# Ranks summed over all chosen tiles, the root's eps and shift on ScalarE, and other queue places around the steps' ends

## The chip, the cores and the metric

One core of a Trainium2 chip runs the kernel. The time is device microseconds (us) of one execution; three executions of the kernel before gave 303.28 (median), 303.23 and 304.65. Engines are TensorE (PE in rows; PEld its weight loads), VectorE (DVE), ScalarE (ACT), GpSimd (POOL) and SyncE (SP, which issues most of the DMAs).

## The reference

A transformer layer in two halves on x of 8 x 256 x 128 in float32 (2048 tokens, 16 tiles of 128):

```python
x = x + tanh(g_xattn) * xattn(layernorm(x), ctx)   # 16 heads of 8, 64 keys, top 32 of a row's scores kept
x = x + tanh(g_ffn) * moe(layernorm(x))            # 8 experts, 128 -> 512 -> 128, top 1
# xattn: scores = Q K^T / sqrt(8); softmax over the 32 largest; times V; @ Wo.T + bo
# moe:   e = argmax(softmax(x @ w_router)); weight p_e; relu(x @ w1[e] + b1[e]) @ w2[e] + b2[e]
```

## The kernel before

Every engine has a list of instructions written out by hand, and semaphores between them. The work goes in steps, one for each tile k of 128 tokens. A step of tile k finds its top 32; the same step does the softmax, values and output projection of tile k-1 (`att`) and the routing of tile k-2 (`rou`).

*Top 32.* Scores are split in two halves of 32 keys. Max and min of the halves make `pairs` (128 x 1024), worked on in two sides of 512. For each side VectorE finds the first eight (`find`, line 819), marks them (`mark`, 827), GpSimd takes them out (`take_out`, `rest`, 474), and VectorE finds the next eight in `rest`. GpSimd then subtracts the row maximum (`less_max`, `z_sb`, 466). TensorE counts what was dropped (lines 1198 to 1200), ScalarE squares it, and VectorE branches on it (`check_ties`) in the next step, ahead of its second search. TensorE waits for this with the tile's transposes.

*Own values and layernorm.* After the output projection ScalarE makes x1 with its sum, the mean and the squares' sum (`own_values`, 630 to 636); GpSimd makes the reciprocal root and the shift in three operations (`rsqrt_second`, 426 to 431), and ScalarE the normalised rows (`normalise_own`, 599).

*Routing.* TensorE forms the logits, VectorE the chosen expert as a 0/1 row of 8 (`chosen`, 919). TensorE's `rank` (1172 to 1174) counts the tokens ahead of each one: in its own tile with the triangular matrix `before`, and in earlier tiles with `seen`, a running sum per chunk that GpSimd adds to at the start of `scatter` (441). VectorE makes the slot (857), ScalarE writes slot and share (`slot_and_share`, 641, 643), and GpSimd scatters the tile's rows by slot to HBM (446). Tiles 0 to 9 are chunk 0, 10 to 15 are chunk 1. After a chunk's last tile VectorE plans blocks of 128 rows, each for one expert (`dispatch`).

*Expert units.* Chunk 0 has 17 units, chunk 1 has 13. A unit loads 128 rows and an expert's weights (578 KB), does transposes, `unit_hidden` with relu on ScalarE (568), products (1137), a bias, and GpSimd adds its rows to `out` (`place`, 455). `BESIDE` puts 3, 3 and 2 units beside steps 13, 14 and 15, and 4, 4 and 1 in the drain, in which `a` is tile 15 and `r` tile 14. The 13 units of chunk 1 follow. SyncE loads their rows and weights (340, 333); each load first reads the block's number into a register (`block_of`, 290). The first three row loads are on ScalarE's queue (707).

*Filler.* `keep_warm` puts matmuls of 128 x 512 (1063) between TensorE's work, of no use to the result.

Of the kernel before, what the change touches and what calls it, by code (L numbers as in the profile page):

```python
# [100 lines left out]
def build(nc, t):  # L101
    ctx = ExitStack()
    with ctx:
# [73 lines left out]
        rstd2 = sb("rstd2", [P, 3])  # L177
# [15 lines left out]
        seen = sb("seen", [P, CHUNKS, E_N], BF16)  # L193
# [52 lines left out]
        mean2, st2, var2, rsq2, r2 = sem("mean2"), sem("st2"), sem("var2"), sem("rsq2"), sem("r2")  # L246
# [4 lines left out]
        seen_zero, seen_ready, slot_ready, blocks_ready = sem("seen_zero"), sem("seen_ready"), sem("slot_ready"), sem("blocks_ready")  # L251
# [51 lines left out]
        def _(sp):  # L303
# [23 lines left out]
            def load_weights(u):  # L327
# [3 lines left out]
                blk = block_of(sp, u)  # L331
# [4 lines left out]
            def load_rows(u):  # L336
# [3 lines left out]
                sp.dma_start(xs_ring[:, u.row_slot, :], t["xs"][u.chunk][bass.ds(block_of(sp, u) * P, P), :]  # L340
                             ).then_inc(xs_in[u.row_slot], 16)
# [36 lines left out]
            for u in last[AHEAD[1]:]:  # L378
                load_rows(u)
                load_weights(u)  # L380
# [4 lines left out]
        def _(pool):  # L385
            nc.gpsimd.memset(half_neg[:], -0.5).then_inc(consts_set, 1)
            nc.gpsimd.memset(ones_col[:], 1.0).then_inc(consts_set, 1)
            nc.gpsimd.memset(ones_bf[:], 1.0).then_inc(consts_set, 1)
            nc.gpsimd.memset(removed_weight[:], DROPPED / REMOVED).then_inc(consts_set, 1)
            nc.gpsimd.memset(less_dropped[:], -float(DROPPED)).then_inc(consts_set, 1)  # L390
            nc.gpsimd.memset(seen[:], 0.0).then_inc(seen_zero, 1)
# [4 lines left out]
            pool.wait_ge(consts_set, 5)  # L396
# [26 lines left out]
            def rsqrt_second(k):  # L423
                pool.wait_ge(st2, k + 1)
                pool.nop(nofuse=True)
                nc.gpsimd.tensor_scalar(rstd2[:, 2:3], var_sum[:], 1.0 / D, EPS, ALU.mult, ALU.add).then_inc(var2, 1)
                pool.wait_ge(var2, k + 1)
                nc.gpsimd.tensor_tensor(rstd2[:, 0:1], rstd2[:, 2:3], half_neg[:], ALU.pow).then_inc(rsq2, 1)
                pool.wait_ge(rsq2, k + 1)
                pool.nop(nofuse=True)  # L430
                nc.gpsimd.tensor_scalar(rstd2[:, 1:2], less_mean[:], rstd2[:, 0:1], None, ALU.mult).then_inc(r2, 1)

            def scatter(k):
# [3 lines left out]
                if k == 0:  # L437
                    pool.wait_ge(seen_zero, 1)
# [82 lines left out]
        def _(act):  # L521
# [3 lines left out]
            act.wait_ge(consts_set, 1)  # L525
# [101 lines left out]
            def own_values(k):  # L627
# [8 lines left out]
                nc.scalar.activation(off_mean[:], x1[:, k, :], ACT.Square, bias=less_mean[:], accum_out=var_sum[:]).then_inc(st2, 1)  # L636
# [21 lines left out]
            def step(k):  # L658
# [753 lines left out]
```

## Time and profile before

| | us |
|---|---|
| median of three runs (lowest, highest) | 303.28 (303.23, 304.65) |
| profiled execution, its own time | 302.28 |
| its span | 300.5 |
| TensorE busy | 266.4 (89%) |
| VectorE busy | 226.4 (75%) |
| GpSimd busy | 177.2 (59%) |
| ScalarE busy | 151.2 (50%) |

The share of an engine is over the whole span. A row of the trace gives the start in us from the span's start, the duration in us, engine, line, operation, tiles written and read, partitions x elements, and how many instructions it merges. In brackets stands how long the engine was idle before it and who released it ("issue": nothing that the profile shows). Matmuls overlap, so their starts tell more than their durations.

### The profile page before, as it was taken

How to read it: one execution, taken by the hardware profiler on the slowest of the kernel's cores; microseconds unless marked ns; L12 is line 12 of the kernel's file. 1: busy time of each engine (PE TensorE's matmuls, PEld its weight loads, DVE VectorE, ACT ScalarE, POOL GpSimd, SP SyncE). 2: the span in 40 equal slices, each digit the busy share in tenths (PEclk: the TensorE clock that was granted, in tenths of full speed). 3: DMA queues.
4: the chain of work that ended last, by engine and by line, in shares of the span. 5: the costliest groups of instructions: out<-in, count | busy, mean ns of one | idle time of the engine just before them, and what ended most of it. 6: DMA issues, size and time to landing. Idle time of an engine off the chain costs nothing.

```text
span 300.5 us, 7215 instructions
## 1 busy us (share of the span) xinstructions
PE 266.4 (89%) x1891; PEld 193.1 (64%) x1912; DVE 226.4 (75%) x1452; ACT 151.2 (50%) x477; POOL 177.2 (59%) x188
## 2 busy tenths in 40 slices
PE   6798999899999999999999989997968998689980
PEld 2363655657565674756657465986867887679980
DVE  4998999799999999999999998896866125223320
ACT  2435458436445444554434344775652756346650
POOL 4385443657557475655647454559585533877864
PEclk9679999999999999999999999999795999989996
DMA  6999500000000000000000057874871601899950
GB/s 205 350 402 368 184 11 12 10 12 10 19 2 19 13 9 21 1 19 8 13 11 12 10 187 245 248 187 88 245 244 12 180 21 16 248 314 261 279 130 0
DMA packets 20064, 34.75 MB, mean 116 GB/s; under 512 B 4401, under 2 KB 13361, under 8 KB 20017
## 3 DMA queue, kind: packets, MB, share of 16 engines
q1 hardware_dynamic: 14320, 31.51, 32.1%
q0 software_dynamic: 4832, 2.13, 4.8%
q10 hardware_dynamic: 864, 0.59, 0.7%
q8 instruction: 15, 0.25, 0.3%
q14 instruction: 33, 0.26, 0.3%
HBM read 21.60 MB, written 13.53 MB: 117 GB/s over the span
## 4 chain that ended last, share of the span: by engine, by line
DVE 41%; PE 25%; issue 15%; ACT 7%; POOL 5%; DMA 3%; DVEq 2%; ACTq 1%; POOLq 1%; SPq 1%
DVE ranks L819 24%; DVE drop L968 3%; PE ps_yx L1137 3%; PE ps_p L1063 3%; PE ps_h L1131 3%; PE ps_att L1219 2%; ACT h_t L568 2%; DVE row_max L814 2%; DVE top_mark L827 2%; PE ps_s L1131 2%; PE ps_s L1137 2%; DMA x_all<-in_x 2%; POOL rest L474 2%; PE ps_p L1189 1%; DMA xs_ring<-xs 1%
## 5 line engine op out<-in xcount | busy, mean ns | idle before, releaser
L1063 PE MATMUL ps_p<-warm_bf 128*128 128x512 bf16 x322 | 77.4, 379 | 1.2 <-issue 0.6
L455 POOL DMA_INDIRECT out<-y_sb,xs_ring x30 | 48.1, 1603 | 15.4 <-issue 12.1
L819 DVE MAX8 ranks<-rest 128x8 f32<-128x32 f32 x512 | 50.5, 175 | 7.3 <-POOL rest L474 7.0
L819 DVE MAX8 ranks<-pairs 128x8 f32<-128x32 f32 x512 | 50.6, 175 | 6.6 <-issue 6.3
L1063 PEld LDWEIGHTS ps_p<-warm_bf 128*128 128x128 bf16 x336 | 31.2, 98 | 31.6 <-issue 1.7
L474 POOL TENSOR_TENSOR rest<-pairs,top_mark 128x512 f32<-128x512 f32 x32 | 39.2, 1225 | 18.1 <-DVE top_mark L827 18.1
L466 POOL TENSOR_TENSOR z_sb<-s_sb,row_max 128x1024 f32<-128x1024 f32 x16 | 30.4, 1902 | 13.4 <-DVE chosen L919 13.4
L441 POOL TENSOR_TENSOR seen<-seen,chosen 128x8 bf16<-128x8 bf16 x16 | 15.2, 947 | 30.3 <-DVE slot_terms L857 30.3
L446 POOL DMA_INDIRECT xs<-rows,slot_now x16 | 17.4, 1088 | 24.5 <-ACT rows L643 24.5
L1219 PEld LDWEIGHTS ps_att<-vb,p_t 128*128 128x128 f32 x256 | 30.5, 192 | 1.3
L1219 PE MATMUL ps_att<-vb,p_t 128*128 128x18 f32 x256 | 29.9, 260 | 0.0
L568 ACT ACTIVATE h_t<-ps_h,w_ring 128x128 f32<-128x128 f32 x76 | 21.7, 370 | 12.5 <-PE ps_h L1131 9.0
L1189 PE MATMUL ps_p<-const,z_sb 128*128 128x128 f32 x128 | 23.9, 281 | 3.0 <-DVEq L851 3.0
L827 DVE SCALAR_TENSOR_TENSOR top_mark<-pairs,ranks 128x512 bf16<-128x512 f32 x32 | 24.0, 750 | 1.1
L1189 PEld LDWEIGHTS ps_p<-const,z_sb 128*128 128x128 f32 x128 | 18.1, 141 | 8.0 <-DVEq L851 4.8
L1190 PE MATMUL ps_p<-drop_id,drop 128*128 128x128 bf16 x128 | 22.7, 219 | 0.0
L606 ACT ACTIVATE p_t<-ps_p 128x1024 f32<-128x1024 f32 x16 | 16.3, 1020 | 11.9 <-PE ps_p L1190 11.9
L1137 PE MATMUL ps_yx<-w_ring,h_t 128*128 128x128 f32 x128 | 19.0, 295 | 3.5 <-ACT h_t L568 2.6
L1131 PE MATMUL ps_h<-xs_t,w_ring 128*128 128x128 f32 x152 | 21.3, 285 | 0.8 <-ACT xs_t L555 0.5
L1131 PEld LDWEIGHTS ps_h<-xs_t,w_ring 128*128 128x128 f32 x152 | 19.3, 199 | 1.7 <-issue 1.7
L1104 PE MATMUL ps_s<-kb,q_t 64*128 64x256 f32 x128 | 19.2, 420 | 0.5 <-ACT q_t L546 0.5
L968 DVE SCALAR_TENSOR_TENSOR drop<-s_sb,limit 128x1024 bf16<-128x1024 f32 x16 | 19.5, 1217 | 0.0
(162 smaller groups left out, 515.9 us busy)
## 6 DMA issues: line engine op xcount, KB each, us to landing
w_ring<-in_w SPq DMA_DIRECT2D x30, 578.0 KB, 5.0
xs<-blank SPq DMA_DIRECT2D x1, 5200.0 KB, 16.0
xs<-blank SPq DMA_DIRECT2D x1, 3120.0 KB, 24.6
xs_ring<-xs SPq DMA_DIRECT2D x27, 65.0 KB, 3.0
out<-x SPq DMA_DIRECT2D x16, 64.0 KB, 1.5
xs<-blank SPq DMA_DIRECT2D x2, 455.0 KB, 20.4
x_all<-in_x SPq DMA_DIRECT2D x1, 768.0 KB, 6.2
out<-y_sb,xs_ring POOLq DMA_INDIRECT x30, 5.4
```

The costliest lines, as they stand in the source:

```text
L455: nc.gpsimd.indirect_dma_start(t["out"], bass.IndirectOffsetOnAxis(xs_ring[:, u.row_slot, PLACE:PLACE + 1].bitcast(U32), 0), y_sb[:, u.tur ...
L466: nc.gpsimd.tensor_tensor(z_sb[:, par].rearrange("p j (h n) -> p (j h) n", h=2), s_sb[:, par], row_max[:, par].unsqueeze(2).to_broadcast([ ...
L474: nc.gpsimd.tensor_tensor(rest[:, rows, :], pairs[:, par, rows, :], top_mark[:, rows, :], ALU.subtract).then_inc(removed, 1)
L568: last = nc.scalar.activation(h_t[:, u.par, c, :], bank[:, c, :], ACT.Relu, bias=w_ring[:, u.slot, 2 * F + c:2 * F + c + 1])
L819: last = nc.vector.max(ranks[:, g, 8 * r:8 * r + 8], src[:, g, :])
L827: nc.vector.scalar_tensor_tensor(top_mark[:, rows, :], pairs[:, k % 2, rows, :], 0.0, ranks[:, rows, 7:8].to_broadcast([P, HEADS, HN]), AL ...
L968: nc.vector.scalar_tensor_tensor(drop[:, k % 2], s_sb[:, k % 2], 0.0, limit[:].unsqueeze(2).to_broadcast([P, HEADS, N]), ALU.add, ALU.is_l ...
L1063: nc.tensor.matmul(bank, warm_bf[:, 0:P], warm_bf[:], start=True, stop=True)
L1131: last = nc.tensor.matmul(bank[:, c, :], w_ring[:, u.slot, c * P:c * P + P], rows_t, start=True, stop=True)
L1137: last = nc.tensor.matmul(y, h_t[:, u.par, c, :], w_ring[:, u.slot, F + c * D:F + c * D + D], start=(c == 0), stop=end and c == FC - 1)
L1189: nc.tensor.matmul(ps_p[:, j, :], z_sb[:, par, j, :], ident, start=True, stop=False, is_transpose=True)
L1219: last = nc.tensor.matmul(ps_pv[:, j, :], p_t[:, j, :], vb[:, k // 2, j, :], start=True, stop=True)
```

## The change

- `rank` adds up `chosen` of all earlier tiles of the chunk instead of multiplying `seen` once; `seen` and its semaphores are gone. For tile 9 these are 21 matmuls instead of 5, for tile 2 four instead of three.
- `own_values` on ScalarE makes variance plus eps, `normalise_own` the shift; GpSimd keeps the power.
- GpSimd's `step` has at most one placement between the two takings-out and the others behind `less_max`, ahead of the scatter.
- On ScalarE, `negate` and `slot_and_share` go ahead of `own_values` in a step. In the drain the last tile's chain is ahead of copy and relu, and `slot_and_share(r)` is behind `own_values(a)`. The three row loads alternate with relus.
- On VectorE's drain `slots(a)` is ahead of `own_share(a)`, and one bias is later. SyncE reads a block's number once for rows and weights.

```diff
 def rsqrt_second(k):
     pool.wait_ge(st2, k + 1)
+    if k >= 1:
+        pool.wait_ge(xn2_ready, k)
     pool.nop(nofuse=True)
-    nc.gpsimd.tensor_scalar(rstd2[:, 2:3], var_sum[:], 1.0 / D, EPS, ALU.mult, ALU.add).then_inc(var2, 1)
-    pool.wait_ge(var2, k + 1)
-    nc.gpsimd.tensor_tensor(rstd2[:, 0:1], rstd2[:, 2:3], half_neg[:], ALU.pow).then_inc(rsq2, 1)
-    pool.wait_ge(rsq2, k + 1)
-    pool.nop(nofuse=True)
-    nc.gpsimd.tensor_scalar(rstd2[:, 1:2], less_mean[:], rstd2[:, 0:1], None, ALU.mult).then_inc(r2, 1)
+    nc.gpsimd.tensor_tensor(rstd2[:], var_eps[:], half_neg[:], ALU.pow).then_inc(r2, 1)
 def scatter(k):
-    pool.wait_ge(rank_read, k + 1)
-    nc.gpsimd.tensor_tensor(seen[:, ch, :], seen[:, ch, :], chosen[:, k, :], ALU.add).then_inc(seen_ready, 1)
     pool.wait_ge(slot_ready, k + 1)
 def step(k):                                   # GpSimd
-    left = beside(k - 1)[2:]
+    left = beside(k - 1)[1:]
     take_out(k, 0)
-    if len(left) >= 1:
-        place(left[0])
+    for u in left[:1]:
+        place(u)
     take_out(k, 1)
     less_max(k)
...
-    u = beside(k)
-    if len(u) >= 1:
-        place(u[0])
+    for u in left[1:] + beside(k)[:1]:
+        place(u)
     if has(k, 2):
         scatter(k - 2)
     if has(k, 1):
         rsqrt_second(k - 1)
-    if len(u) >= 2:
-        place(u[1])
 def normalise_own(k):                          # ScalarE
     act.wait_ge(r2, k + 1)
-    nc.scalar.activation(rows[:, k, 0:D], x1[:, k, :], ACT.Identity,
-                         scale=rstd2[:, 0:1], bias=rstd2[:, 1:2]).then_inc(xn2_ready, 1)
+    nc.scalar.activation(shift2[:], less_mean[:], ACT.Copy, scale=rstd2[:]).then_inc(shifted, 1)
+    act.wait_ge(shifted, k + 1)
+    nc.scalar.activation(rows[:, k, 0:D], x1[:, k, :], ACT.Identity, scale=rstd2[:], bias=shift2[:]).then_inc(xn2_ready, 1)
 def own_values(k):
...
-    nc.scalar.activation(off_mean[:], x1[:, k, :], ACT.Square, bias=less_mean[:], accum_out=var_sum[:]).then_inc(st2, 1)
+    nc.scalar.activation(off_mean[:], x1[:, k, :], ACT.Square, bias=less_mean[:], accum_out=var_sum[:]).then_inc(squared, 1)
+    act.wait_ge(squared, k + 1)
+    nc.scalar.activation(var_eps[:], var_sum[:], ACT.Identity, scale=1.0 / D, bias=eps[:]).then_inc(st2, 1)
 def drain():                                   # ScalarE, its end
...
-    for unit in units_after()[:FIRST_ROWS]:
-        load_rows(unit)
+    first = units_after()[:FIRST_ROWS]
+    load_rows(first[0])
     unit_hidden(v[3])
+    load_rows(first[1])
     unit_hidden(w[0])
+    load_rows(first[2])
 def rank(k):                                   # TensorE
...
     if k + 1 == STARTS[ch + 1]:
-        nc.tensor.matmul(ps_total, ones_bf[:], seen[:, ch, :], start=True, stop=False)
-        nc.tensor.matmul(ps_total, ones_bf[:], own, start=False, stop=True)
-    nc.tensor.matmul(ps_rank, before[:], own, start=True, stop=False)
-    nc.tensor.matmul(ps_rank, ones_bf[:], seen[:, ch, :], start=False, stop=False)
-    nc.tensor.matmul(ps_rank, first_row_bf[:], base[:, ch, :], start=False, stop=True).then_inc(rank_mm, 1)
+        for j in range(STARTS[ch], k + 1):
+            nc.tensor.matmul(ps_total, ones_bf[:], chosen[:, j, :], start=(j == STARTS[ch]), stop=(j == k))
+    nc.tensor.matmul(ps_rank, first_row_bf[:], base[:, ch, :], start=True, stop=False)
+    for j in range(STARTS[ch], k):
+        nc.tensor.matmul(ps_rank, ones_bf[:], chosen[:, j, :], start=False, stop=False)
+    nc.tensor.matmul(ps_rank, before[:], chosen[:, k, :], start=False, stop=True).then_inc(rank_mm, 1)
 for u in last[AHEAD[1]:]:                      # SyncE
-    load_rows(u)
-    load_weights(u)
+    blk = block_of(sp, u)
+    load_rows(u, blk)
+    load_weights(u, blk)
```

GpSimd from the scatter of tile 11 in step 13 to that of tile 12 in step 14, before (`rest` is a taking-out, `out` a placement, `z_sb` the subtraction, `xs` the scatter):

```order
L446 DMA xs<-rows,slot_now 7040x130
L426 TENSOR_SCALAR rstd<-var_sum 128x1
L428 TENSOR_TENSOR rstd<-rstd,half_neg 128x1
L431 TENSOR_SCALAR rstd<-less_mean,rstd 128x1
L455 DMA out<-y_sb,xs_ring 2048x128
L474 TENSOR_TENSOR rest<-pairs,top_mark 128x512
L455 DMA out<-y_sb,xs_ring 2048x128
L474 TENSOR_TENSOR rest<-pairs,top_mark 128x512
L466 TENSOR_TENSOR z_sb<-s_sb,row_max 128x1024
L455 DMA out<-y_sb,xs_ring 2048x128
L441 TENSOR_TENSOR seen<-seen,chosen 128x8
L446 DMA xs<-rows,slot_now 7040x130
```

The same stretch of the change:

```order
L445 DMA xs<-rows,slot_now 7040x130
L433 TENSOR_TENSOR rstd<-var_eps,half_neg 128x1
L473 TENSOR_TENSOR rest<-pairs,top_mark 128x512
L454 DMA out<-y_sb,xs_ring 2048x128
L473 TENSOR_TENSOR rest<-pairs,top_mark 128x512
L465 TENSOR_TENSOR z_sb<-s_sb,row_max 128x1024
L454 DMA out<-y_sb,xs_ring 2048x128 x2
L445 DMA xs<-rows,slot_now 7040x130
```

No placement is ahead of the first taking-out any more, and two are between `z_sb` and the scatter where one was.

ScalarE in the drain, from the context copy of tile 15 to its own slot, before (`c_t` is that copy; `x`, `less_mean`, `off_mean` the own values; `h_t` a unit's four relus; `xs_t` the copy of four units' rows):

```order
L625 ACTIVATE c_t<-ps_att 128x128
L641 ACTIVATE slot_now<-slot_f 128x1
L643 ACTIVATE rows<-share,tg 128x1
L630 ACTIVATE x,sum<-ps_att 128x128
L634 ACTIVATE less_mean<-sum 128x1
L636 ACTIVATE off_mean,var_sum<-x,less_mean 128x128
L568 ACTIVATE h_t<-ps_s,w_ring 128x128 x4
L555 ACTIVATE xs_t<-ps_p 128x512
L568 ACTIVATE h_t<-ps_h,w_ring 128x128 x4
L599 ACTIVATE rows<-x,rstd 128x128
```

The same stretch of the change:

```order
L622 ACTIVATE c_t<-ps_att 128x128
L564 ACTIVATE h_t<-ps_s,w_ring 128x128 x4
L627 ACTIVATE x,sum<-ps_att 128x128
L631 ACTIVATE less_mean<-sum 128x1
L633 ACTIVATE off_mean,var_sum<-x,less_mean 128x128
L635 ACTIVATE var_eps<-var_sum,eps 128x1
L640 ACTIVATE slot_now<-slot_f 128x1
L642 ACTIVATE rows<-share,tg 128x1
L595 ACTIVATE shift<-less_mean,rstd 128x1
L597 ACTIVATE rows<-x,shift,rstd 128x128
```

One relu group and tile 14's slot and share change sides of the own values, and copy and relus follow the normalised rows.

## Rows read from the trace of the kernel before

**Rows 1.** Timeline of VectorE and GpSimd in step 7, columns as told above.

```profile
106.03 0.69 DVE L827 SCALAR_TENSOR_TENSOR top_mark<-pairs,ranks 128x512 bf16<-128x512 f32 x1
...
107.86 1.15 POOL L474 TENSOR_TENSOR rest<-pairs,top_mark 128x512 f32<-128x512 f32 x1
108.51 1.04 DVE L827 SCALAR_TENSOR_TENSOR top_mark<-pairs,ranks 128x512 bf16<-128x512 f32 x1
```

**Rows 2.** Timeline of TensorE, steps 6 and 7: count, rank, filler, next count.

```profile
105.40 0.19 PE L1198 MATMUL ps_att<-ones_col,count 128*1 128x1 f32 x2
...
112.55 0.17 PE L1172 MATMUL ps_rou<-chosen,before 128*128 128x8 bf16 x1
...
112.62 1.46 PE L1063 MATMUL ps_p<-warm_bf 128*128 128x512 bf16 x6
...
118.44 0.19 PE L1198 MATMUL ps_att<-ones_col,count 128*1 128x1 f32 x2
```

**Rows 3.** Timeline of VectorE, step 3.

```profile
57.59 1.59 DVE L819 MAX8 ranks<-rest 128x8 f32<-128x32 f32 x16 [1.38 <-POOL rest L474]
```

**Rows 4.** Timeline of GpSimd and VectorE, steps 13 and 14.

```profile
201.96 0.30 POOL L431 TENSOR_SCALAR rstd<-less_mean,rstd 128x1 f32<-128x1 f32 x1 [0.18 <-POOL rstd L428]
202.75 2.05 POOL L455 DMA_INDIRECT out<-y_sb,xs_ring  x1 [0.48 <-issue]
204.28 1.71 POOL L474 TENSOR_TENSOR rest<-pairs,top_mark 128x512 f32<-128x512 f32 x1
...
206.09 1.58 DVE L819 MAX8 ranks<-rest 128x8 f32<-128x32 f32 x16 [2.79 <-POOL rest L474]
...
208.06 0.90 DVE L919 TENSOR_SCALAR chosen<-const,idx 128x8 bf16<-128x8 f32 x1
```

**Rows 5.** Windows: busy us of PE, PEld, DVE, ACT, POOL; clock, DMA share, GB/s.

```profile
226.00:230.00 4.00, 3.61 (x18) 3.21 (x18) 3.93 (x24) 0.94 (x3) 2.13 (x2) 0.50 0.00 0
```

**Rows 6.** Timeline of TensorE and VectorE: unit products in steps 14 and 15, rank, count.

```profile
214.15 1.06 PE L1137 MATMUL ps_p<-w_ring,h_t 128*128 128x128 f32 x8
...
225.96 0.11 PEld L1172 LDWEIGHTS ps_rou<-chosen,before 128*128 128x128 bf16 x1 [2.72 <-DVE chosen L919]
...
227.75 0.29 DVE L925 TENSOR_TENSOR cn<-ps_att,rden 128x128 f32<-128x128 f32 x1
...
231.70 1.91 PE L1137 MATMUL ps_p<-w_ring,h_t 128*128 128x128 f32 x8
...
233.97 0.19 PE L1198 MATMUL ps_att<-ones_col,count 128*1 128x1 f32 x2
```

**Rows 7.** Timeline of ScalarE: the relu behind the row loads.

```profile
259.78 1.14 ACT L568 ACTIVATE h_t<-ps_h,w_ring 128x128 f32<-128x128 f32 x4 [3.39 <-DMA out<-y_sb,xs_ring]
```

**Rows 8.** Timeline of SyncE (weight loads) and TensorE (row transposes), last part.

```profile
279.79 0.33 SPq L333 DMA_DIRECT2D w_ring<-in_w  x1
...
282.39 0.33 SPq L333 DMA_DIRECT2D w_ring<-in_w  x1
...
279.06 0.27 PE L1118 MATMUL ps_p<-const,xs_ring 128*128 128x128 f32 x1
...
280.96 0.27 PE L1118 MATMUL ps_p<-const,xs_ring 128*128 128x128 f32 x1
...
287.84 0.33 PE L1118 MATMUL ps_p<-const,xs_ring 128*128 128x128 f32 x1 [0.67 <-DMA xs_ring<-xs]
```

**Rows 9.** Groups by line: count, busy us, mean ns, idle before.

```profile
L441 POOL TENSOR_TENSOR seen<-seen,chosen 128x8 bf16<-128x8 bf16 x16 | 15.2, 947 | 30.3 <-DVE slot_terms L857 30.3
...
L426 POOL TENSOR_SCALAR rstd<-var_sum 128x1 f32<-128x1 f32 x16 | 5.2, 324 | 4.1 <-ACT off_mean L636 3.6
...
L431 POOL TENSOR_SCALAR rstd<-less_mean,rstd 128x1 f32<-128x1 f32 x16 | 4.9, 306 | 2.8 <-POOL rstd L428 2.8
...
L634 ACT ACTIVATE less_mean<-sum 128x1 f32<-128x1 f32 x16 | 3.2, 203 | 0.5
```

**Rows 10.** Timeline of GpSimd: scatter of tile 14 in the drain.

```profile
244.34 1.03 POOL L446 DMA_INDIRECT xs<-rows,slot_now  x1 [1.50 <-ACT rows L643]
```

More of the change, by code:

```diff
@@ L176, in build @@
         wo_g = sb("wo_g", [P, D])
-        rstd2 = sb("rstd2", [P, 3])
+        rstd2 = sb("rstd2", [P, 1])
+        shift2 = sb("shift2", [P, 1])
+        var_eps = sb("var_eps", [P, 1])
+        eps = sb("eps", [P, 1])
         xn2_t = sb("xn2_t", [P, P])
@@ L192, in build @@
         last_unit = sb("last_unit", [P, E_N])
-        seen = sb("seen", [P, CHUNKS, E_N], BF16)
         base = sb("base", [P, CHUNKS, E_N], BF16)
@@ L334, in load_weights, with load_rows @@
                              ).then_inc(w_in[u.slot], 16)
-            def load_rows(u):
+            def load_rows(u, blk=None):
                 if u.n >= ROWS:
@@ L339, in load_rows @@
                     sp.wait_ge(stored[left.turn], 16 * (left.turns + 1))
-                sp.dma_start(xs_ring[:, u.row_slot, :], t["xs"][u.chunk][bass.ds(block_of(sp, u) * P, P), :]
+                blk = block_of(sp, u) if blk is None else blk
+                sp.dma_start(xs_ring[:, u.row_slot, :], t["xs"][u.chunk][bass.ds(blk * P, P), :]
                              ).then_inc(xs_in[u.row_slot], 16)
@@ L395, in _ @@
             nc.gpsimd.memset(vb[64:128, :, :, 2 * HD + 1:VW], 1.0).then_inc(vb_zero, 1)
-            pool.wait_ge(consts_set, 5)
+            pool.wait_ge(consts_set, 6)
             pool.wait_ge(vb_zero, 3)
@@ L492, in step @@
                     rsqrt_second(k - 1)
-                if len(u) >= 2:
-                    place(u[1])
             def drain():
                 late = beside(TILES) + beside(TILES + 1) + beside(TILES + 2)
-                for left in beside(TILES - 1)[2:]:
+                for left in beside(TILES - 1)[1:]:
                     place(left)
@@ L524, in _ @@
             act.dma_start(wq[:], t["wq"]).then_inc(w_q, 16)
-            act.wait_ge(consts_set, 1)
+            act.wait_ge(consts_set, 6)
             nc.scalar.activation(warm[:], half_neg[:], ACT.Exp)
@@ L687, in step @@
                     spread_keys(range(HH // 2, HH))
+                if has(k, -1):
+                    negate(k + 1)
                 if u[2]:
                     unit_hidden(u[2])
+                if has(k, 2):
+                    slot_and_share(k - 2)
                 if has(k, 1):
                     own_values(k - 1)
-                if has(k, -1):
-                    negate(k + 1)
-                if has(k, 2):
-                    slot_and_share(k - 2)
                 if k in FRONT_STEP:
@@ L719, in drain @@
                 context(a)
+                unit_hidden(u[2])
+                own_values(a)
                 slot_and_share(r)
-                own_values(a)
-                unit_hidden(u[2])
+                normalise_own(a)
+                router_rows(a)
                 group_rows(TILES + 1)
                 unit_hidden(u[3])
-                normalise_own(a)
-                router_rows(a)
-                unit_hidden(v[0])
                 router_exponentials(a)
                 slot_and_share(a)
+                unit_hidden(v[0])
                 unit_hidden(v[1])
@@ L990, in drain @@
                 unit_bias(u[3])
-                unit_bias(v[0])
                 route(a)
+                slots(a)
                 own_share(a)
-                slots(a)
                 dispatch(chunk_of(a))
                 unit_out(u[3])
+                unit_bias(v[0])
                 unit_bias(v[1])
@@ L1161, in rank @@
                 ch = chunk_of(k)
-                own = chosen[:, k, :]
                 pe.wait_ge(chosen_ready, k + 1)
@@ L1339, in _ @@
             last.then_inc(v_mm, 1)
-            pe.wait_ge(consts_set, 5)
+            pe.wait_ge(consts_set, 6)
             pe.wait_ge(rows_set, 4)
```

14 lines of the change are left out of this document (5 added, 9 removed).

## The prediction

> **What bounds the kernel now.** I read the stretches by engine first, then the costliest groups, then each engine's rows in order of time at the places that the change touches. The kernel has four parts: 13 steps in which only attention runs (to about 183 us), steps 13 to 15 in which finished expert units run beside it (to 230), the drain with the last tile's routing (to 262), and the 13 units of the last chunk (to 300.5).
>
> In the first part VectorE is the busiest, and two others stand close behind it. GpSimd takes the top eight out of a half (`rest`, line 474) while VectorE marks the other half. The mark is 0.69 us alone; the one at 108.51 took 1.04 and ended 0.54 after the taking-out that started at 107.86 [rows 1]. So GpSimd, which comes late to that taking-out because of `seen`, the scatter and three operations for one reciprocal root, lengthens VectorE's step by up to 0.35 us. TensorE is full as well: from one step's count to the next are 118.44 - 105.40 = 13.04 us, nearly all matmuls in order, among them the three of a rank, which together take from 112.55 to 112.62 [rows 2]. VectorE cannot run ahead of this loop for long, since its tie check needs the count.
>
> In step 3, and in steps 14 and 15, VectorE stands still for GpSimd: 1.38 us [rows 3], then 2.79 at 206.09 [rows 4], and the same 2.79 again a step later. The rows of GpSimd say why: at 202.26 it is done with the roots, then issues a placement of a unit's output, and only then takes out the half that VectorE marked long before [rows 4]. The delay hits TensorE too. It waits 2.72 us for `chosen` ahead of its rank, runs at 1.2 GHz from 226 to 230 (granted clock 0.50 [rows 5]), needs 1.91 us for products that take 1.06 at 2.4 GHz, and reaches the count only at 233.97, 6.2 us after `cn` began [rows 6].
>
> In the drain the last scatter hangs on the last tile's chain. Behind it ScalarE waits and issues three row loads one after the other, with a relu queued behind them that starts 3.39 us late [rows 7]. In the last part TensorE does a unit in 280.96 - 279.06 = 1.90 us, but SyncE gives a pair of loads only every 282.39 - 279.79 = 2.60 us, and is caught by TensorE at the end [rows 8].
>
> **The change part by part.** The sum is made against the profiled execution's own 302.28 us (span 300.5 and 1.8 around it). The median shown is 303.28, 1.0 above; I add that at the end.
>
> *GpSimd's work.* Each step loses `seen` (0.95), the multiply-add (0.32) and the shift (0.31), together 1.6 us with their gaps about 1.9 [rows 9]. ScalarE gains two operations on one column, 0.20 each by the row of its like [rows 9]. It has room in each step, and the rows of a slot now come ahead of the own values, so the scatter may start about 1 us earlier and is no longer behind `seen`.
>
> *Step 3.* The stall of 1.38 [rows 3] goes; the count's square, queued behind the longer own values on ScalarE, takes back some. Bounds 0 and 1.38; I take 1.1 gained, near the upper end, since GpSimd is then ready before the mark.
>
> *Steps 4 to 11.* The lock on the mark goes, at most 0.35 in each of eight steps, 2.8 in all. Against it, the rank of tile k takes the sum from all earlier tiles of its chunk: 36 matmuls more for tiles 2 to 9 and 8 more for the total, 44. Three go in 0.07 us [rows 2], so one is 0.023 and all are 1.0, on a loop that already takes 13.04. What VectorE gains it must wait for the count. Bounds: 2.8 gained, 1.0 lost; I take 0, as the loop of TensorE decides.
> That price is the weak one. By the Trainium skill (TensorE: Matmul & The Clock Gate, LDWEIGHTS) a load of 128 columns takes about 107 ns; if loads set the pace, 44 would cost 4.7 us, and by that estimate the result would come 3.7 us later than mine.
>
> *Step 14.* The first placement moves from ahead of the first taking-out to between the two, the second behind the subtraction `z_sb`. A placement ahead of a taking-out costs GpSimd 205.99 - 202.26 - 1.15 = 2.6 us [rows 1, 4]. The first half is then out well before VectorE has searched the second, so 2.79 goes. The second taking-out ends 3.7 after the first, about as VectorE wants it: it searches 1.6 and routes. `chosen`, 0.90 [rows 4] because a taking-out runs beside it, gets shorter, but routing then waits some tenths for TensorE's logits, which stand behind scores and a unit's product. I take 3.0. Bounds 0 (the wait moves to the second half) and 3.6.
> *Step 15.* The same wait goes, 3.0 with the same bounds. But three placements at up to 2.6 us stand in each of these steps, 7.8 of some 13, and two of them are ahead of the scatter and the root.
> *From there to the drain.* With `chosen` in time TensorE does not idle before the rank and should stay at 2.4 GHz. From `cn` to the count are transpose, copy, output, one unit's products and the bias: I put 3.3 instead of 6.2, 2.9 gained. The root for tile 14, late by the placements ahead of it, gives back 1.1, as ScalarE's normalising stands ahead of the exponentials. Net 1.8; bounds 0 and 3.9.
>
> *The last tile.* Its normalising now stands ahead of copy and relu, and its slots no longer wait for the share. But the slot and share of tile 14 go behind its own values, and GpSimd's scatter of tile 14 (now at 244.34 [rows 10]) comes ahead of the root of tile 15 in its queue. That root comes some 1.8 later; the freed relu gives back most. I take 0.1 lost; bounds 1.5 gained, 1.8 lost. TensorE's units behind it shift but have until the last rows land.
>
> *Row loads.* ScalarE now issues one load, then a relu, and so on. Of the 3.39 [rows 7] two loads' issue, some 2.2, leaves the relu's way. Loads two and three go out later in return, and the first product of the last chunk needs two. I take 1.0; bounds 0 and 2.2.
> *SyncE's pairs.* Nine pairs read the block number once instead of twice. TensorE's transposes at 280.96 and 287.84 are three units apart, 6.88 instead of 5.70 [rows 8]: 1.2 lost to late loads. If a pair gets below 1.9 us all of it comes back; if it stays at 2.6, none. A pair loses one of two register loads, so I take 1.2; bounds 0 and 1.2.
>
> Sum: 1.1 + 0 + 3.0 + 3.0 + 1.8 - 0.1 + 1.0 + 1.2 = 11.0. The execution comes to 291.3, and the median, 1.0 above, to **292.3 us**.
>
> **The rivals.** A measurement of this kernel can tell some 0.5%, 1.5 us, from no change.
>
> *GpSimd becomes the bound of steps 14 and 15.* The deferred placements push the second taking-out and the root. For it: 7.8 us of placements. Against: it is idle in much of step 13. Half of the 6.0 stays, TensorE still idles and the 1.8 is lost too: 292.3 + 3.0 + 1.8 = 297.1. Chance 0.20.
> *Each added matmul waits for its own weights.* For it: a load's row shows 0.11 us [rows 6]; against it the three that start within 0.07 [rows 2]. 44 x 0.11 = 4.8 instead of 1.0 gives 292.3 + 3.8 = 296.1. Chance 0.10. The Trainium skill's page named above would have this.
> *TensorE's loop, slower than before.* If load and matmul went one after the other because all of a rank add into the same cells, one would cost 0.11 + 0.17 = 0.28 [rows 2, 6]: 56 more in all tiles are 15.7 where I count 1.3, so 292.3 + 14.4 = 306.7. It decides from 0.25 us each on, where the eleven are used up and 1.5 more. Rows 2 speak against it, though there only two add to a running sum. Chance 0.03.
> *It takes more away than I think.* If TensorE has slack of its own and the last tile's chain shortens as meant, the lower bounds of those terms give 2.0 and 1.6, so 288.7. Chance 0.15.
> *The edits at the end do nothing:* loads are bound by the transfers, not by issuing. Then 1.2 and 1.0 stay: 294.5. Chance 0.07.
> The forecast, within two us of its number, has the remaining 0.45.
>
> **How the numbers follow.** The range 288.5 to 297.5 holds all but the slow rival and the ends of the others. Slower by over 0.5% is the third rival, 0.03; within 0.5% would need some 9.5 of the 11.0 to fail, several at once, 0.04; faster 0.93.
>
> **What would show it.** Right: no wait of VectorE for `rest` over 0.5 us; marks at 0.69; a granted clock of 1.0 where it was 0.50; the count of step 15 some 3.3 after `cn`; no wait of TensorE for row loads near the end; steps 4 to 11 no shorter than 13.0. Wrong: ranks that take over 0.5 us on TensorE outside the total's step; a wait for the second taking-out in the place of the first; exponentials of tile 15 behind a late root; `xs` scattered for tile 15 later relative to its `cn` than now.

## The result, and the profile after

The changed kernel took 293.74 us (median of four runs, 292.66 to 298.57), the kernel before 303.25 (302.23 to 304.65) beside it: a ratio of 0.967, with a 95% interval of 0.961 to 0.973. The profiled execution took 292.66, with a span of 290.7. The forecast was 292.3 for the median and 291.3 for the profiled execution. Ratios leave out executions in a slower state of the chip (here the one of 298.57), while medians take in all.

Four marks cut both traces into the same stretches: the start of VectorE's row maximum of a step, the start of `cn` and of TensorE's count, the first row load of the last chunk, and the last placement.

| stretch | before | after | gained | forecast |
|---|---|---|---|---|
| start and steps 0 to 2 | 50.88 | 52.25 | -1.4 | 0 |
| step 3 | 14.03 | 12.75 | 1.3 | 1.1 |
| steps 4 to 11 | 103.74 | 104.03 | -0.3 | 0 |
| steps 12, 13 | 29.01 | 29.15 | -0.1 | 0 |
| step 14 | 16.50 | 13.36 | 3.1 | 3.0 |
| step 15 to `cn` of tile 14 | 13.59 | 9.42 | 4.2 | 3.0 |
| `cn` to the count | 6.22 | 3.45 | 2.8 | 2.9 |
| count to the first row load | 23.18 | 25.65 | -2.5 | -1.2 |
| first row load to last placement | 37.72 | 35.03 | 2.7 | 2.2 |
| all | 294.87 | 285.09 | 9.8 | 11.0 |

(In the forecast's column -1.2 is the late root of tile 14 with the last tile's chain, 2.2 the row loads with SyncE's pairs.)

The timeline of VectorE, GpSimd and TensorE in step 7, which answers to [rows 1, 2]:

```profile
105.59 0.19 PE L1197 MATMUL ps_att<-ones_col,count 128*1 128x1 f32 x2
...
106.01 0.69 DVE L828 SCALAR_TENSOR_TENSOR top_mark<-pairs,ranks 128x512 bf16<-128x512 f32 x1
...
106.86 1.16 POOL L473 TENSOR_TENSOR rest<-pairs,top_mark 128x512 f32<-128x512 f32 x1 [1.28 <-DVE top_mark L828]
...
108.70 0.69 DVE L828 SCALAR_TENSOR_TENSOR top_mark<-pairs,ranks 128x512 bf16<-128x512 f32 x1
...
112.74 0.17 PE L1170 MATMUL ps_rou<-base,first_row_bf 128*128 128x8 bf16 x1
112.76 0.27 PE L1172 MATMUL ps_rou<-chosen,ones_bf 128*128 128x8 bf16 x5
...
112.89 0.17 PE L1173 MATMUL ps_rou<-chosen,before 128*128 128x8 bf16 x1
...
118.73 0.19 PE L1197 MATMUL ps_att<-ones_col,count 128*1 128x1 f32 x2
```

GpSimd now stands idle for 1.28 us before a taking-out, and the second mark takes 0.69 where it took 1.04. By the Trainium skill (SBUF — State Buffer, SBUF: two separate sides) a VectorE operation with two inputs in SBUF and a GpSimd operation that reads SBUF shut each other out for a whole instruction. The traces agree: before, the mark at 108.51 ended 0.54 after the taking-out beside it; here no mark starts beside a taking-out, and all 32 marks take 0.69. It brought no time: from count to count are 118.73 - 105.59 = 13.14 us, against 13.04. The seven matmuls of the rank start within 0.15 us.

GpSimd and VectorE in step 14, which answer to [rows 4]:

```profile
198.92 0.99 POOL L445 DMA_INDIRECT xs<-rows,slot_now  x1 [0.44 <-issue]
199.93 0.58 POOL L433 TENSOR_TENSOR rstd<-var_eps,half_neg 128x1 f32<-128x1 f32 x1
...
201.23 1.16 POOL L473 TENSOR_TENSOR rest<-pairs,top_mark 128x512 f32<-128x512 f32 x1 [0.72 <-DVE top_mark L828]
202.57 1.61 POOL L454 DMA_INDIRECT out<-y_sb,xs_ring  x1 [0.17 <-issue]
...
203.74 1.58 DVE L820 MAX8 ranks<-rest 128x8 f32<-128x32 f32 x16
203.98 1.40 POOL L473 TENSOR_TENSOR rest<-pairs,top_mark 128x512 f32<-128x512 f32 x1
```

Both taking-outs start as soon as VectorE has marked the half, the root ends at 200.51 where GpSimd's last of three ended at 202.26, and the search at 203.74 has no wait in brackets, where 2.79 stood. The next rows are TensorE's and VectorE's in step 15, which answer to [rows 6], and the windows over the same work, which answer to [rows 5]:

```profile
219.77 1.14 PE L1138 MATMUL ps_yx<-w_ring,h_t 128*128 128x128 f32 x8
...
220.96 0.29 DVE L926 TENSOR_TENSOR cn<-ps_att,rden 128x128 f32<-128x128 f32 x1
...
223.20 1.06 PE L1138 MATMUL ps_p<-w_ring,h_t 128*128 128x128 f32 x8
...
224.41 0.19 PE L1197 MATMUL ps_att<-ones_col,count 128*1 128x1 f32 x2
```

```profile
214.00:218.00 4.00, 3.77 (x34) 3.00 (x33) 3.56 (x30) 3.44 (x11) 3.80 (x5) 1.00 1.04 384
218.00:222.00 4.00, 3.68 (x37) 3.44 (x36) 3.86 (x32) 1.97 (x8) 3.45 (x3) 1.00 0.70 232
```

TensorE keeps 2.4 GHz (granted clock 1.00), its products take 1.06 to 1.14, and the count comes 3.45 after `cn`.

Then the gain stops. The drain of the changed kernel, in order of time, with its windows behind:

```profile
236.21 0.29 ACT L635 ACTIVATE var_eps<-var_sum,eps 128x1 f32<-128x1 f32 x1
236.41 0.18 ACT L640 ACTIVATE slot_now<-slot_f 128x1 uint32<-128x1 f32 x1
236.51 0.28 ACT L642 ACTIVATE rows<-share,tg 128x1 f32<-128x1 f32 x1
...
237.57 1.01 POOL L445 DMA_INDIRECT xs<-rows,slot_now  x1 [8.96 <-ACT rows L642]
238.61 0.58 POOL L433 TENSOR_TENSOR rstd<-var_eps,half_neg 128x1 f32<-128x1 f32 x1
239.22 0.29 ACT L595 ACTIVATE shift<-less_mean,rstd 128x1 f32<-128x1 f32 x1 [2.44 <-POOL rstd L433]
...
240.10 0.33 PE L1207 MATMUL ps_rou<-const,rows 128*128 128x128 f32 x1 [1.97 <-ACT rows L597]
...
243.20 2.06 PE L1138 MATMUL ps_yx<-w_ring,h_t 128*128 128x128 f32 x8
...
248.71 0.27 PE L1113 MATMUL ps_p<-const,xs_ring 128*128 128x128 f32 x1
```

```profile
240.00:243.00 3.00, 2.35 (x17) 2.03 (x18) 0.65 (x4) 2.32 (x10) 0.99 (x1) 0.80 0.23 22
243.00:245.00 2.00, 2.00 (x22) 2.00 (x19) 1.48 (x10) 1.41 (x6) 0.24 (x1) 0.50 0.00 0
```

`var_eps` is there at 236.50, yet the root starts at 238.61: GpSimd does nothing for 8.96 us and then issues the scatter of tile 14 first, because its rows come from the slot and share that now stand behind the own values. ScalarE waits 2.44 us, TensorE 1.97, after which its clock is at 1.2 GHz and one unit's products need 2.06. The count in [rows 6] and the scatter in [rows 10] lay 10.37 us apart; here the scatter comes 13.16 after the count. The last row is TensorE's transpose of the last unit's rows in the drain; ScalarE copies them, and the first row load of the last chunk follows 1.35 us after the transpose.

At the end of the drain a wait was exchanged for another. The relu behind the first row load [rows 7] starts 0.48 us after the load, and TensorE's product behind it waits 0.15 where it waited 2.31 (at 261.07 before). But the rows then land late:

```profile
250.06 0.36 ACTq L706 DMA_DIRECT2D xs_ring<-xs  x1
...
250.54 1.14 ACT L564 ACTIVATE h_t<-ps_h,w_ring 128x128 f32<-128x128 f32 x4 [1.20 <-PE ps_h L1132]
...
251.82 1.13 PE L1138 MATMUL ps_yx<-w_ring,h_t 128*128 128x128 f32 x8 [0.15 <-ACT h_t L564]
...
255.68 0.33 PE L1119 MATMUL ps_p<-const,xs_ring 128*128 128x128 f32 x1 [0.60 <-DMA xs_ring<-xs]
...
257.54 0.33 PE L1119 MATMUL ps_p<-const,xs_ring 128*128 128x128 f32 x1 [1.53 <-DMA xs_ring<-xs]
...
263.31 0.33 SPq L335 DMA_DIRECT2D w_ring<-in_w  x1
...
265.31 0.33 SPq L335 DMA_DIRECT2D w_ring<-in_w  x1
```

SyncE's pairs are 2.00 us apart instead of the 2.60 of [rows 8], and later transposes stand 1.89 apart to the end without a wait for rows.

### The profile page after: what moved, and what is told of

Its sections match the earlier page's. It is cut to its first block, busy times and chain, and to the rows that moved or that the text cites. A ratio compares the mean times of both kernels' runs of the same rounds, so it can differ in the third digit from the quotient of the medians.

```text
span 290.7 us, 7250 instructions
## 1 busy us (share of the span) xinstructions
PE 260.9 (90%) x1946; PEld 190.7 (66%) x1968; DVE 223.9 (77%) x1452; ACT 159.1 (55%) x509; POOL 152.5 (52%) x140
## 4 chain that ended last, share of the span: by engine, by line
DVE 43%; PE 21%; issue 17%; POOL 6%; ACT 4%; DMA 3%; DVEq 2%; POOLq 1%; ACTq 0%; SPq 0%
DVE ranks L820 26%; POOL out L454 6%; DVE drop L969 4%; PE ps_att L1218 3%; PE ps_h L1132 3%; DVE row_max L815 2%; PE ps_yx L1138 2%; PE ps_s L1105 2%; DMA xs_ring<-xs 2%; PE ps_p L1188 2%; DVE cross L955 2%; DVE top_mark L828 2%; PE ps_p L1064 2%; DVE limit L960 2%; DMA x_all<-in_x 1%
## 5 line engine op out<-in xcount | busy, mean ns | idle before, releaser
L473 POOL TENSOR_TENSOR rest<-pairs,top_mark 128x512 f32<-128x512 f32 x32 | 37.8, 1183 | 42.1 <-DVE top_mark L828 42.1
L454 POOL DMA_INDIRECT out<-y_sb,xs_ring x30 | 47.8, 1595 | 11.6 <-issue 11.0
L445 POOL DMA_INDIRECT xs<-rows,slot_now x16 | 16.5, 1032 | 50.4 <-ACT rows L642 41.2
L603 ACT ACTIVATE p_t<-ps_p 128x1024 f32<-128x1024 f32 x16 | 16.4, 1023 | 25.1 <-PE ps_p L1189 25.1
L1189 PE MATMUL ps_p<-drop_id,drop 128*128 128x128 bf16 x128 | 23.3, 222 | 0.0
L828 DVE SCALAR_TENSOR_TENSOR top_mark<-pairs,ranks 128x512 bf16<-128x512 f32 x32 | 22.1, 692 | 1.1
L622 ACT ACTIVATE c_t<-ps_att 128x128 f32<-128x128 f32 x16 | 4.4, 277 | 31.0 <-PE ps_att L1223 31.0
L1132 PE MATMUL ps_h<-xs_t,w_ring 128*128 128x128 f32 x152 | 20.5, 278 | 0.5 <-ACT xs_t L551 0.5
L1105 PE MATMUL ps_s<-kb,q_t 64*128 64x256 f32 x128 | 20.0, 436 | 0.7 <-ACT q_t L542 0.7
L1132 PEld LDWEIGHTS ps_h<-xs_t,w_ring 128*128 128x128 f32 x152 | 18.7, 193 | 1.2 <-issue 1.2
```

What stands on the lines that cost most here:

```text
L454: nc.gpsimd.indirect_dma_start(t["out"], bass.IndirectOffsetOnAxis(xs_ring[:, u.row_slot, PLACE:PLACE + 1].bitcast(U32), 0), y_sb[:, u.tur ...
L473: nc.gpsimd.tensor_tensor(rest[:, rows, :], pairs[:, par, rows, :], top_mark[:, rows, :], ALU.subtract).then_inc(removed, 1)
L828: nc.vector.scalar_tensor_tensor(top_mark[:, rows, :], pairs[:, k % 2, rows, :], 0.0, ranks[:, rows, 7:8].to_broadcast([P, HEADS, HN]), AL ...
L1105: last = nc.tensor.matmul(ps_s[:, heads, :], q_t[rows, k, :], kb[rows, b, own, :], start=True, stop=True)
L1132: last = nc.tensor.matmul(bank[:, c, :], w_ring[:, u.slot, c * P:c * P + P], rows_t, start=True, stop=True)
```

## The experiments

Three questions: which part of the change removed the waits of steps 14 and 15; why the drain got longer; what the edits at the end are worth. Ratios are to the kernel before, each with its 95% interval.

**r1_after_again** is the changed kernel once more.

> The changed kernel once more, to have it on the same chip as the next three. If the 14.2 us of step 1 in its first profile (13.0 before) is where TensorE's clock fell in that one execution and not part of the change, another execution has step 1 at some 13.0 and the time is 1.2 us lower; if it belongs to the change, step 1 is 14.2 again. Either way a ratio of 0.965 to 0.970.

It took 294.48 us, ratio 0.970 (0.960 to 0.980). Step 1 lasted 12.97 instead of 14.20, so the 1.2 lost there in the first profile is an accident of that execution: in it TensorE's score products at 31.44 took 2.08 us instead of 1.14, at a granted clock of 0.77 to 0.80. The same 14.2 us stand in step 1 of r2 and r4, which are the kernel before with one part changed. Other profiles have such a fall in one or more of steps 1, 3, 6, 9, 10 and 11, or none, with 1.2 to 1.6 us each. From here on I compare stretches, not only totals.

**r2_only_places** is the kernel before with GpSimd's new order of placements and nothing else.

```diff
-    left = beside(k - 1)[2:]
+    left = beside(k - 1)[1:]
     take_out(k, 0)
...
-    u = beside(k)
-    if len(u) >= 1:
-        place(u[0])
+    for u in left[1:] + beside(k)[:1]:
+        place(u)
     if has(k, 2):
         scatter(k - 2)
     if has(k, 1):
         rsqrt_second(k - 1)
-    if len(u) >= 2:
-        place(u[1])
...
-    for left in beside(TILES - 1)[2:]:          # drain
+    for left in beside(TILES - 1)[1:]:
```

> The kernel before with GpSimd's new order of placements alone; seen and the three operations of the root stay. My theory (the placement ahead of the first taking-out was the stall, and with it gone TensorE stays at 2.4 GHz): most of steps 14 and 15 comes, the time falls by 5 to 8 us, with no wait of VectorE for the first taking-out. The rival (GpSimd becomes the bound once seen and the root's operations, 1.9 us a step, are still there): the gain is 2 to 4 us, with waits for the second taking-out or a late root.

296.01 us, ratio 0.974 (0.968 to 0.980). From the row maximum of step 14 to the count of step 15 it takes 29.23 us; before 36.31, the change 26.23. The order alone is 7.1 of 10.1. GpSimd in step 14:

```profile
201.93 1.01 POOL L446 DMA_INDIRECT xs<-rows,slot_now  x1 [1.65 <-ACT rows L640]
202.97 0.20 POOL L426 TENSOR_SCALAR rstd<-var_sum 128x1 f32<-128x1 f32 x1
203.25 0.58 POOL L428 TENSOR_TENSOR rstd<-rstd,half_neg 128x1 f32<-128x1 f32 x1
204.01 0.30 POOL L431 TENSOR_SCALAR rstd<-less_mean,rstd 128x1 f32<-128x1 f32 x1 [0.18 <-POOL rstd L428]
204.28 1.14 POOL L474 TENSOR_TENSOR rest<-pairs,top_mark 128x512 f32<-128x512 f32 x1
205.60 1.88 POOL L455 DMA_INDIRECT out<-y_sb,xs_ring  x1 [0.18 <-issue]
```

The taking-out follows the shift without a gap: it comes late by the root's three operations, but no longer behind a placement, and VectorE does not wait. Step 3 stays at 14.17 with its 1.38 [rows 3]; that gain belongs to another part of the change.

**r3_places_back** is the other half: the change with the old order of placements (the diff of r2, turned round).

> The changed kernel with the old order of placements. If the order is what makes steps 14 and 15 shorter, 5 to 8 us of the gain are lost and the waits for the first taking-out are back at 1 to 3 us. If the lighter GpSimd (no seen, one operation for the root) does it alone, under 2 us are lost.

295.38 us, ratio 0.973 (0.967 to 0.978). The same stretch takes 27.66, 8.7 of the 10.1, again with no wait of VectorE for `rest`. So either half alone removes most, since the wait was a sum of a placement and of late operations, of which VectorE's own delay covers one. Their gains, 7.1 and 8.7, overlap by 5.7. Step 3 takes 12.64.

This half holds two things that make GpSimd's taking-out earlier, and no run separates them: the lighter root, and ScalarE's new order, by which the scatter gets its rows sooner. The scatter of tile 12 in the trace of the kernel before:

```profile
199.88 1.01 POOL L446 DMA_INDIRECT xs<-rows,slot_now  x1 [1.65 <-ACT rows L643]
```

It starts 2.22 us after the row maximum of step 14; in the change 198.92 is 0.74 after it. The root ends 4.60 after the row maximum before and 2.33 in the change. So of 2.3 us that GpSimd is earlier there, 1.5 come from the rows and 0.8 from the shorter root. In step 3 the root's end moves from 5.49 to 3.48, of which the scatter's earlier start is 0.74.

**r4_only_ranks** is the kernel before with ranks from all chosen tiles and without `seen`; root, placements, ScalarE and SyncE as before.

```diff
-    pool.wait_ge(rank_read, k + 1)
-    nc.gpsimd.tensor_tensor(seen[:, ch, :], seen[:, ch, :], chosen[:, k, :], ALU.add).then_inc(seen_ready, 1)
...
-    nc.tensor.matmul(ps_rank, ones_bf[:], seen[:, ch, :], start=False, stop=False)
+    for j in range(STARTS[ch], k):
+        nc.tensor.matmul(ps_rank, ones_bf[:], chosen[:, j, :], start=False, stop=False)
...
```

> The kernel before with the ranks from all chosen tiles alone, seen gone. Price of 0.023 us for a matmul: steps 4 to 11 within 0.5 us of before, time 0 to 1 us less (seen, 0.95 us of GpSimd a step, is on the way to the scatter in steps 14 and 15). If a matmul waits for its own weights (0.11 us each), steps 4 to 11 get some 3 to 4 us longer.

303.80 us, ratio 1.001 (0.998 to 1.005): nothing. The two waits of 2.79 and the 1.38 of step 3 stand as before, since the scatter waits 1.91 us for ScalarE's rows in step 14, and `seen` had fitted into that wait. Steps 4 to 11 take 104.13 against 103.74.

**r8_16_more** prices the added matmuls: the change with 16 more of them in front of each rank, whose result is thrown away (for tiles 9 and 15, where the total is formed, none).

```diff
+    if k + 1 != STARTS[ch + 1]:
+        for j in range(16):
+            nc.tensor.matmul(ps_total, ones_bf[:], chosen[:, k, :], start=(j == 0), stop=(j == 15))
     nc.tensor.matmul(ps_rank, first_row_bf[:], base[:, ch, :], start=True, stop=False)
```

> The changed kernel with 16 matmuls of the rank's shape more in each of 14 ranks (sums of the chosen rows into cells that are written again before they are read). At 0.023 us each they add 0.37 us to a step of TensorE's loop and, if that loop sets the pace in steps 4 to 11, up to 3 us there; if VectorE has slack over it, less. If a matmul waits for its weights (0.11), 1.8 us a step and some 13 us.

```profile
87.24 0.57 PEld L1172 LDWEIGHTS ps_rou<-chosen,ones_bf 128*128 128x128 bf16 x16
87.35 0.55 PE L1172 MATMUL ps_rou<-chosen,ones_bf 128*128 128x8 bf16 x16
...
87.76 0.17 PE L1173 MATMUL ps_rou<-base,first_row_bf 128*128 128x8 bf16 x1
```

Sixteen start within 87.76 - 87.35 = 0.41 us, 0.026 each, though all add into the same cells. Steps 4 and 7 to 11, which no clock fall disturbs, are each 0.39 to 0.41 longer than in the change (step 5 by 0.24): TensorE's loop passes on all of it, and it sets the pace. In its one run it took 299.01 us, with falls of the clock in steps 3 and 6. By the Trainium skill (TensorE: Matmul & The Clock Gate, LDWEIGHTS) a load of 128 columns takes about 107 ns; sixteen would be 1.7 us by that estimate, and the trace disagrees, with 0.57 for the sixteen loads.

**r5_slot_back** puts slot and share of tile 14 back ahead of the last own values in ScalarE's drain.

```diff
     context(a)
+    slot_and_share(r)
     unit_hidden(u[2])
     own_values(a)
-    slot_and_share(r)
     normalise_own(a)
```

> The changed kernel with tile 14's slot and share ahead of tile 15's own values in the drain, as before. My theory: the root of tile 15 is late because GpSimd's scatter of tile 14 waits for that slot; with it back the root comes some 1.5 us earlier, TensorE does not fall to 1.2 GHz at 243, and the last scatter starts 18.5 to 19.2 us after the count instead of 20.3; time 1 to 2 us less than the change. The rival (the row loads and the weights set the start of the last chunk, whatever the chain does) has the last scatter earlier and the same time within 0.5 us.

**288.30 us**, ratio 0.951 (0.945 to 0.957), whose interval lies below that of the change. From the count to the first row load are 22.55 us instead of 25.65.

```profile
236.34 1.01 POOL L445 DMA_INDIRECT xs<-rows,slot_now  x1 [6.46 <-ACT rows L642]
...
238.11 0.57 POOL L433 TENSOR_TENSOR rstd<-var_eps,half_neg 128x1 f32<-128x1 f32 x1 [0.76 <-DVE y_sb L907]
...
239.59 0.33 PE L1207 MATMUL ps_rou<-const,rows 128*128 128x128 f32 x1 [0.20 <-ACT rows L597]
...
242.16 1.14 PE L1138 MATMUL ps_yx<-w_ring,h_t 128*128 128x128 f32 x8
...
246.86 0.27 PE L1113 MATMUL ps_p<-const,xs_ring 128*128 128x128 f32 x1
```

The count of this execution was at 225.66, 1.25 later than in the change's, and the root is still 0.50 earlier. The products take 1.14, not 2.06. The 3.1 us split in two: TensorE transposes the normalised rows (L1207) 13.93 after the count instead of 15.69, 1.8 earlier; and from there to its last row transpose (L1113) it needs 7.27 instead of 8.61, 1.3 less at the full clock. The clock falls behind the wait of 1.97 in all six profiles that keep the change's order here (the change's two, r3, r6, r7, r8), and does not fall there in the four that undo it (r5, r9, r10, r11). The ratios of r5 and the change differ by more than the stretch, by some 5 us; where the other 2 us are was not found.

**r9_root_first** reaches the same from the other side: ScalarE's list as in the change, but GpSimd's root ahead of the scatter.

```diff
-    scatter(TILES - 2)
     rsqrt_second(TILES - 1)
+    scatter(TILES - 2)
     place(late[0])
```

> The change, with GpSimd's root of the last tile ahead of its scatter of tile 14; ScalarE's list stays as the change has it, slot and share of tile 14 behind the last own values. Theory (the change's slot and share hold up that scatter, and with it the root; TensorE then idles for 2 us and its clock falls): the root starts some 2 us earlier (236.5 to 237), ScalarE's shift waits under 0.6 instead of 2.44, the unit products at 241 to 243 take 1.1 each instead of 1.6 to 2.1, scatter of tile 15 comes 18 to 18.5 after the last count instead of 20.2, and the time is 288 to 290. Rival (what r5 gained came from the relu group and slot that stand elsewhere on ScalarE, not from the root): the time stays within 1 us of the change's, 293 to 294.5.

290.25 us, ratio 0.954 (0.948 to 0.960).

```profile
240.05 0.57 POOL L433 TENSOR_TENSOR rstd<-var_eps,half_neg 128x1 f32<-128x1 f32 x1 [8.08 <-ACT var_eps L635]
240.95 1.06 POOL L445 DMA_INDIRECT xs<-rows,slot_now  x1 [0.33 <-issue]
...
244.10 1.14 PE L1138 MATMUL ps_yx<-w_ring,h_t 128*128 128x128 f32 x8
```

```profile
243.00:246.00 3.00, 3.00 (x37) 2.93 (x36) 1.98 (x13) 2.59 (x12) 1.22 (x2) 1.00 0.26 22
```

The root follows `var_eps`, starts 12.27 after the count instead of 14.20, the clock stays at 1.00 in this window, and from count to first load are 22.37 us. ScalarE's order is the change's, so the rival (that r5 won by where the relu group stands) falls: what cost 3.1 us was the scatter ahead of the root.

**r11_slot_and_root** has both edits.

> r5_slot_back with the root of the last tile ahead of the scatter of tile 14 on GpSimd as well. In r5 ScalarE's shift still waits 0.78 for the root. Theory (the root is on the path that ends last): up to 0.7 us less than r5, 287.5 to 288.5. Rival (with the slot back in its place the root is early enough, and the scatter of tile 14, now behind it, is what counts): 288.3 to 289.5, no gain.

289.22 us, ratio 0.952 (0.945 to 0.960); count to first load 22.55, as in r5. One of the two is enough.

**r6_loads_first** is the change with the three row loads issued in one piece ahead of both relu groups, and **r10_slot_and_loads** is r5 with the same edit.

```diff
-    load_rows(first[0])
+    for unit in first:
+        load_rows(unit)
     unit_hidden(v[3])
-    load_rows(first[1])
     unit_hidden(w[0])
-    load_rows(first[2])
```

> The changed kernel with the three row loads in one piece ahead of two relus, as before. If alternating them gains what I said, 1.0 us is lost. The first profiles speak against it: from the last scatter to the first output of the last chunk are 16.1 us before and 16.5 and 17.9 with the change, since loads two and three go out later. By that the time is the same or up to 1.5 us less.

> r5_slot_back with all three row loads ahead of the two relu groups, as before the change. In r5 the first relu group of the last chunk no longer comes at a clock fall, so the order of loads and relus should be seen by itself. Theory (the alternating of loads and relus moved nothing that anyone waits for, since the placements' and transfers' ends set the last chunk's start): within 1 us of r5, 287.5 to 289.5. Rival (alternating is worth the 1.0 that I predicted, hidden in the change by the late scatter): 289.3 to 290.5, and the first outputs of the last chunk come 1 us later from the first load.

r6 took 293.56 us, ratio 0.970 (0.965 to 0.975), and r10 292.08, ratio 0.960 (0.954 to 0.967). From the first load to the last placement r6 needs 34.96 us against 35.03 of the change, r10 34.94 against 34.37 of r5. In r6 the relu and its product wait again, and the transposes do not:

```profile
252.90 1.14 ACT L564 ACTIVATE h_t<-ps_h,w_ring 128x128 f32<-128x128 f32 x4 [3.38 <-DMA out<-y_sb,xs_ring]
...
254.19 1.13 PE L1137 MATMUL ps_yx<-w_ring,h_t 128*128 128x128 f32 x8 [2.33 <-ACT h_t L564]
```

The first product of the last chunk starts 7.51 us after the first load in r6 and 7.65 in the change. The alternating order exchanges 2.3 us of waiting for the relu for 2.1 of waiting for rows (0.60 and 1.53 above). The medians of r5 and r10 differ by more than their stretches, and three steps of r10's profile have a clock fall (1, 9 and 11); the intervals overlap, so between these two I call it unclear. r10's median lies above both ranges that were expected. By stretches the order of loads and relus is worth nothing that can be told: from the first load to the last placement are 34.94 and 34.96 us with the loads first, and 34.37 to 35.46 with alternating loads in the five profiles whose clock does not fall there (the change's first, r5, r8, r9, r11).

**r7_number_twice** is the change with SyncE reading the block's number for each load again.

```diff
-    blk = block_of(sp, u)
-    load_rows(u, blk)
-    load_weights(u, blk)
+    load_rows(u)
+    load_weights(u)
```

> The changed kernel with SyncE reading a block's number twice a pair. If the pairs at 2.6 us are what made TensorE wait for rows near the end, the waits are back and 1.0 to 1.3 us are lost from the first output of the last chunk to the last placement (25.1 us before, 23.8 with the change). If transfers bind, nothing changes.

294.96 us, ratio 0.974 (0.967 to 0.981); between this and the change nothing can be told apart. Pairs are 2.6 us apart again, yet no transpose at the end waits for rows: from the first output of the last chunk to the last placement are 23.8 us in this kernel and in the change, 25.1 before. Its first output comes 12.8 us after the first load, 1.6 later than in the change's first profile (11.2) and 0.3 later than in its second (12.5). That is a fall of the granted clock behind the waits for rows, from 259 to 263 in this profile and from 257 to 261 in the change's second; its first has none there. The fall also gave SyncE a lead: its first pair of the nine comes 8.1 us ahead of the first output, 6.3 in the change's first profile and 5.9 before. So that r7 has no late rows may be owed to it in part. If 5.9 of lead loses the 1.25 at the end, 6.5, which r7 would have without the fall, loses some 0.7 by my estimate; no run shows it.

## Why the prediction came out as it did

*Step 3.* 1.3 gained, 1.1 forecast. r2 lacks the gain and r3 has it, so it belongs to the lighter root with ScalarE's earlier rows; leaving `seen` out gives none of it (r4), though the sum on GpSimd's work counted it with 0.95 a step.

*Steps 4 to 11.* 0.3 lost, 0 forecast. The lock on the mark went without a gain, a matmul costs 0.026 (r8) where 0.023 was taken, and the loop of TensorE decides. Why the 44 cost 0.3 to 0.4 us in all (here and in r4) and not the 1.1 that r8's price gives was not tried; what no longer waits for `seen` may be the rest.

*Steps 14 and 15.* 3.1 and 4.2 gained, 3.0 and 3.0 forecast. The cause was as read, the placement and the late root ahead of a taking-out, but it is two causes with one wait, and with either gone the wait goes. I had taken step 15's gain as the wait of 2.79 and a little; of the rest, part lies where TensorE had waited for `chosen` and ran slowly (granted clock 0.52 from 224 to 227.75 before, 1.00 over the whole step after), which I had counted only from `cn` on.

*From `cn` to the count.* 2.8 gained, 2.9 forecast. The 1.1 that a late root of tile 14 was to give back did not come: it starts 1.83 after the count, where the three operations began 1.21 after it before, and `cn` of tile 15 follows the count by 8.38 instead of 8.16. That step of the forecast was wrong in size, 0.2 instead of 1.1.

*The last tile.* This is the step that failed. I saw the mechanism (slot and share behind the own values, so the scatter ahead of the root) and priced it at 1.8 late, given back by the freed relu. From the count to the first row load the change loses 2.5, of which 0.2 is the root of tile 14; 2.3 stand against my 0.1 and outside its bounds, and undoing the one edit (r5) or its effect (r9) brings back 3.1 to 3.3. Half of the 2.5 is lateness: TensorE transposes the last tile's rows 15.69 after the count instead of 14.44. The other half was left out: behind 1.97 us of waiting the products run at half the clock, and TensorE needs 8.61 us from there to its last row transpose instead of 7.40. I had read just that pair of rows, a wait and then 0.50, in step 15 [rows 5, 6], and did not apply it to the wait that my own term made. The freed relu did not make up for it. One of the prediction's own signs of being wrong came true with it: the scatter of tile 15 starts 11.97 after its `cn`, 11.56 before.

*Row loads and SyncE's pairs.* 2.7 gained in the first profile and 1.4 in the second (36.35 us from load to last placement), 2.2 forecast, but not for the reasons given. The alternating loads are worth nothing: of the 2.2 us that left the relu's way, the wait for rows took all. What the first profile gained from the first load to the first output, 12.64 down to 11.20, is a clock fall that did not happen. Before, the product that waited 2.31 for the relu was followed by others of 1.91 at a granted clock of 0.61 (261 to 264). In r4, with the same loads, the wait is 2.42, the clock stays at 1.00 and the stretch is 11.24. Over all profiles it is 10.5 to 11.6 without a fall and 12.4 to 12.8 with one. Why the clock falls behind one such wait and not behind another stays open. From the first output to the last placement 1.25 were gained, as forecast, and no rows are late; but r7, with pairs of 2.6 us, has this too, so how much of it is the pairs' 2.0 us stays open.

*The sum.* 9.6 us for the profiled execution against 11.0. That the total came out close is partly luck, since misses cancelled: steps 14 and 15 gave 1.3 more than thought and the root of tile 14 took 0.9 less, while the last tile's chain took 2.2 more; 1.2 was lost to the accident of step 1, and 1.4 gained by the clock fall of the last chunk, which the profile before had and this one had not. Of the rivals the fifth is half right, since the edits at the end do little by themselves, though that stretch got shorter. The others did not come: GpSimd did not become the bound, since deferred placements fit behind the subtraction; a matmul does not wait 0.11 for its weights; TensorE's loop is longer by some 0.04 us a step, not by 14 in all.

## What to carry to other kernels

A wait at the head of a strict queue is often the sum of several late things, and removing either makes it go: measure each alone before adding up gains. When an instruction is moved back on one engine, look for the first instruction of another engine's queue that waits for it, and for what stands behind that one: here a scatter that nobody needed yet held the root that all waited for. And give an idle stretch of TensorE two prices: the wait alone, and the wait plus the matmuls behind it at half the clock. In the drain it was the second, 3.1 us where the lateness alone was 1.8; behind waits of 2.3 to 2.4 us in r4, r6 and r10 the clock stayed up.

## What the runs showed of the hardware

The granted clock fell in some executions of one kernel and not in others, in steps whose instructions are the same: step 1 took 12.97 us or 14.20. In the profile of r5 steps 9 and 10 took 13.96 and 14.85 us (in the change's first 12.56 and 13.44), at a granted clock of 0.87 from 126 to 140 and 0.92 from 140 to 154; in that of r11 no step has such a fall, and its span is 286.5. At 1.2 to 1.6 us a fall, and with none to three of them in the steps of a profile, this alone moves a run of the kernel by up to some 4 us by my estimate, more than most of its edits do.
